# Block 0 of a fused expert-MLP, layer-norm and gated low-rank kernel: another order of loads, casts and Gram steps

## The diff under test

x of block 0 is loaded in two column halves, the second behind the first cut of `wi_raw`. VectorE casts that first cut; GpSimd casts all four cuts of `wo_hi` and takes its first Gram factor behind them. TensorE does the products of up tiles 0 and 1 interleaved, with the Gram products among them, and starts with 7 instead of 9 warm-up matmuls. One Gram step stands in the up phase of block 0, five in that of blocks 1 to 3, and the normalisation behind the last step comes after all eight `h_low` of block 3.

```diff
-        WARM = 9
+        WARM = 7
-        GS_UNITS = ((0, 2, 4, 7), (1, 3, 5, 7), (1, 3, 5, 7), (0, 2, 4, 6))
-        gs_places = [(0, "start", 0)]
+        GS_UNITS = ((5,), (0, 2, 3, 5, 7), (0, 2, 3, 5, 7), (0, 2, 4, 6, 7))
+        gs_places = []
@@ sync
-            sp.dma_start(xr[:, 0:TB, :], x_v[:, 0:TB, :]).then_inc(x_in[0], 16)
-            sp.dma_start(UV[:, 0, :, :], U.rearrange("(k p) r -> p k r", p=P)).then_inc(uv_in, 16)
+            sp.dma_start(xr[:, 0:TB, 0:P], x_v[:, 0:TB, 0:P]).then_inc(x0_in, 16)
...
                 sp.dma_start(wi_raw[:, :, cut], wi_of(0)[:, :, cut]).then_inc(wi_in[c], 16)
                 if c == 0:
+                    sp.dma_start(xr[:, 0:TB, P:H], x_v[:, 0:TB, P:H]).then_inc(x_in[0], 16)
@@ gpsimd
+            pool.wait_ge(wo_in[0], 16)
+            for c in range(WC):
+                finish(g.tensor_copy(wo_cut(wo_hi, 0, c), wo_raw[:, c * KCUT:(c + 1) * KCUT, :]), wo0_hi)
             gs_factor(0)
-            gs_next(0, "start", 0)
@@ scalar
+            act.dma_start(UV[:, 0, :, :], U.rearrange("(k p) r -> p k r", p=P)).then_inc(uv_in, 16)
             act.dma_start(UV[:, 1, :, :], V.rearrange("(k p) r -> p k r", p=P)).then_inc(uv_in, 16)
...
             tx_evac(0, 0)
-            w0_part(0)
             tx_evac(0, 1)
-            w0_part(1)
             act.wait_ge(setup_pe, 1)
             nc.scalar.activation(biT[:], misc[:, 0:B * NI], ACT.Copy).then_inc(setup_act, 1)
+            w0_part(1)
             w0_part(2)
@@ vector
-            dve.wait_ge(gram_pe, 1)
-            v.tensor_copy(gram[:], dn[0][0:2 * R, 0:R])
-            link(v.tensor_copy(gs[:, 0:R], dn[0][0:2 * R, 0:R]))
-            gs_spread(0)
-            gs_outer(0)
-
+            dve.wait_ge(wi_in[0], 16)
+            v.tensor_copy(wi_cut(wi_hi, 0, 0), wi_raw[:, :, 0:WCUT]).then_inc(wi00_hi, 1)
             tx_rest(0, 0)
-            dve.wait_ge(wi0_hi, 1)
+            dve.wait_ge(wi00_hi, 1)
             wi_rest(0, 0, wi0_lo)
             tx_rest(0, 1)
-            gs_step(0)
...
-                    if blk == 0 and 2 <= it < 2 + WC:
-                        if it == 2:
-                            dve.wait_ge(wo_in[0], 16)
-                        c = it - 2
-
-                        v.tensor_copy(wo_cut(wo_hi, 0, c), wo_raw[:, c * KCUT:(c + 1) * KCUT, :])\
-                         .then_inc(wo0_hi, 1)
                     h_low(u)
...
+                    if blk == 0 and it == 3:
+                        dve.wait_ge(gram_pe, 1)
+                        v.tensor_copy(gram[:], dn[1][0:2 * R, 0:R])
+                        link(v.tensor_copy(gs[:, 0:R], dn[1][0:2 * R, 0:R]))
+                        gs_spread(0)
+                        gs_outer(0)
...
-                    if blk == NB - 1 and it == NI - 2:
-                        dve.wait_ge(norms_in, 1)
-                        v.tensor_tensor(gs_d[:], gs_ne[:], eye2[:], ALU.mult).then_inc(norm_done, 1)
-                    if blk == NB - 1 and it == NI - 1:
-                        dve.wait_ge(norm_done, 1)
-                        v.reduce_sum(gs_dn[:], gs_d[:], axis=AX_X).then_inc(norm_done, 1)
...
+                if blk == NB - 1:
+                    dve.wait_ge(norms_in, 1)
+                    v.tensor_tensor(gs_d[:], gs_ne[:], eye2[:], ALU.mult).then_inc(norm_done, 1)
+                    dve.wait_ge(norm_done, 1)
+                    v.reduce_sum(gs_dn[:], gs_d[:], axis=AX_X).then_inc(norm_done, 1)
...
+                    v.transpose(LnT[:], Ln[:]).then_inc(alg_dve, 1)
@@ tensor
             keep_warm(WARM)
             x_transposes(0, 0)
-            pe.wait_ge(uv_in, 32)
-            for m in range(2):
-                for k in range(KH):
-                    last = nc.tensor.matmul(dn[0][m * R:(m + 1) * R, 0:R], UV[:, m, k, :], UV[:, m, k, :],
-                                            start=(k == 0), stop=(k == KH - 1))
-            last.then_inc(gram_pe, 1)
+            up_product(0, 0, HH, True, False)
+            up_product(1, 0, HH, True, False)
             x_transposes(0, 1)
             pe.wait_ge(bi_in, 32)
             nc.tensor.transpose(misc[:, 0:B * NI], bi_sb[:], ident[0:B * NI, 0:B * NI])\
               .then_inc(setup_pe, 1)
+            for part in (HL, LH):
+                for u in (0, 1):
+                    up_product(u, 0, part, False, False)
+            pe.wait_ge(uv_in, 32)
+            for m in range(2):
+                for k in range(KH):
+                    last = nc.tensor.matmul(dn[1][m * R:(m + 1) * R, 0:R], UV[:, m, k, :], UV[:, m, k, :],
+                                            start=(k == 0), stop=(k == KH - 1))
+            last.then_inc(gram_pe, 1)
+            for u in (0, 1):
+                for part in (HH, LH, HL):
+                    up_product(u, 1, part, False, part is HL)
 
             for blk in range(NB):
                 for it in range(NI):
-                    up_unit(blk * NI + it)
+                    if blk > 0 or it > 1:
+                        up_unit(blk * NI + it)
```

More of the change, by code:

```diff
@@ L170, in cond_seq_kernel @@
         wi0_lo = sem("wi0_lo")
+        wi00_hi = sem("wi00_hi")
+        x0_in = sem("x0_in")
         wo0_hi = sem("wo0_hi")
@@ L283, in _ @@
                              src.rearrange("(a n) -> a n", a=1)).then_inc(bias_in, 16)
-            sp.wait_ge(wi0_hi, WC)
+            sp.wait_ge(wi0_hi, WC - 1)
             sp.wait_ge(wi0_lo, WC)
@@ L676, in _ @@
             v.tensor_scalar(bo_sgn[:], ident[0:2, 1:2], -2.0, 1.0, ALU.mult, ALU.add)
-            dve.wait_ge(gram_pe, 1)
-            v.tensor_copy(gram[:], dn[0][0:2 * R, 0:R])
-            link(v.tensor_copy(gs[:, 0:R], dn[0][0:2 * R, 0:R]))
-            gs_spread(0)
-            gs_outer(0)
+            dve.wait_ge(wi_in[0], 16)
+            v.tensor_copy(wi_cut(wi_hi, 0, 0), wi_raw[:, :, 0:WCUT]).then_inc(wi00_hi, 1)
             tx_rest(0, 0)
-            dve.wait_ge(wi0_hi, 1)
+            dve.wait_ge(wi00_hi, 1)
             wi_rest(0, 0, wi0_lo)
             tx_rest(0, 1)
-            gs_step(0)
             for c in (1, 2):
-                dve.wait_ge(wi0_hi, c + 1)
+                dve.wait_ge(wi0_hi, c)
                 wi_rest(0, c, wi0_lo)
@@ L705, in _ @@
                         bo_split()
+                    if blk == 0 and it == 3:
[4 more added lines that the diff above has]
+                        gs_outer(0)
                     if blk == 0 and it + 3 < WC:
-                        dve.wait_ge(wi0_hi, it + 4)
+                        dve.wait_ge(wi0_hi, it + 3)
                         wi_rest(0, it + 3, wi0_lo)
@@ L721, in _ @@
                         w1_rest(blk * WC - 1)
-                    if blk == NB - 1 and it == NI - 2:
-                        dve.wait_ge(norms_in, 1)
-                        v.tensor_tensor(gs_d[:], gs_ne[:], eye2[:], ALU.mult).then_inc(norm_done, 1)
-                    if blk == NB - 1 and it == NI - 1:
-                        dve.wait_ge(norm_done, 1)
-                        v.reduce_sum(gs_dn[:], gs_d[:], axis=AX_X).then_inc(norm_done, 1)
[L729 to L735, removed]
+                if blk == NB - 1:
[3 more added lines that the diff above has]
+                    v.reduce_sum(gs_dn[:], gs_d[:], axis=AX_X).then_inc(norm_done, 1)
+                    dve.wait_ge(norm_done, 2)
+                    v.reciprocal(gs_rn[:], gs_dn[:]).then_inc(norm_done, 1)
+                    dve.wait_ge(norm_done, 3)
+                    v.tensor_scalar(Ln[:], gs[:, R:2 * R], gs_rn[:], None, ALU.mult)\
+                     .then_inc(norm_done, 1)
+                    dve.wait_ge(norm_done, 4)
+                    v.transpose(LnT[:], Ln[:]).then_inc(alg_dve, 1)
                 if blk + 1 < NB:
@@ L823, in x_transposes @@
             def x_transposes(blk, k):
-                pe.wait_ge(x_in[blk], 16)
+                pe.wait_ge(x0_in if (blk, k) == (0, 0) else x_in[blk], 16)
                 if blk >= 1:
@@ L857, in last_transposes @@
                     last.then_inc(th_done, 1)
+            HH, HL, LH = (wi_hi, xT_hi), (wi_hi, xT_lo), (wi_lo, xT_hi)
             def up_unit(u):
                 blk, it = divmod(u, NI)
-                b, s = blk // BPS, blk % 2
                 if it >= NI - 2:
@@ L872, in up_unit @@
                     pe.wait_ge(g_act, 2)
-                cut = slice(it * P, (it + 1) * P)
[L874 to L889, removed]
@@ L890, in up_unit, with up_product @@
-                last.then_inc(up_done, 1)
+                order = [(0, HH), (0, HL), (1, HH), (0, LH), (1, LH), (1, HL)]
+                for n, (k, part) in enumerate(order):
+                    up_product(u, k, part, n == 0, n == len(order) - 1)
+            def up_product(u, k, part, first, final_one):
+                blk, it = divmod(u, NI)
+                b, s = blk // BPS, blk % 2
+                cut = slice(it * P, (it + 1) * P)
+                w, xs = part
+                if it == 0:
+                    pe.wait_ge(tx_lo if xs is xT_lo else tx_hi, KH * blk + k + 1)
```

(18 more changed lines are left out.)

## The computation

```python
h = gelu(einsum('bsh,bhi->bsi', x, Wi[idx]) + bi[idx], approximate=False)   # 256 -> 1024
r = einsum('bsi,bih->bsh', h, Wo[idx]) + bo[idx] + x                        # 1024 -> 256
y = (r - mean) * rsqrt(var + 1e-12) * gamma[idx] + beta[idx]
# second layer
basis = gram_schmidt(U) @ gram_schmidt(V).T        # U, V: 256 x 32, 32 columns, one after the other
gate = sigmoid(relu(mean_s(y) @ w1.T + b1) @ w2.T + b2) * sigmoid(score)
out = y + gate * ((y @ basis) @ basis.T[:, :32] @ resp_w.T + resp_b + safety_bias)
```

## Where the time went without the edit

| what | value |
|---|---|
| time, median of 3 runs | 133.7 us (131.97 to 133.74) |
| profiled execution, own time | 132.0 us |
| its span | 130.2 us |
| PE busy | 121.8 us (94%) |
| DVE busy | 97.1 us (75%) |
| ACT busy | 72.7 us (56%) |
| POOL busy | 68.4 us (53%) |
| mean granted TensorE clock | 0.995 |

### Its profile

How to read it: one execution, slowest core, us unless ns; L and a number is a source line. 1 busy time by engine, 2 the same in 40 slices (tenths; PEclk the granted TensorE clock), 3 DMA queues, 4 the chain that set the end, 5 groups by cost and what they waited for, 6 DMA issues and landing times.

```text
span 130.2 us, 2448 instructions
## 1 busy us (share of the span) xinstructions
PE 121.8 (94%) x773; PEld 106.1 (81%) x773; DVE 97.1 (75%) x323; ACT 72.7 (56%) x158; POOL 68.4 (53%) x127
## 2 busy tenths in 40 slices
PE   5989997799999999999999999999999999999950
PEld 5958886699988899999888999988889679796830
DVE  3089899975999998668898966776594649888471
ACT  4079985555239979872999644339892050222230
POOL 6258646067886765788875658876460200121030
PEclk9999999999999999999999999999999999999997
DMA  1799999982000000000000000000000000134036
GB/s 54 212 279 315 189 122 286 351 247 102 5 5 0 0 0 0 5 0 3 0 0 0 5 0 0 0 0 5 0 3 0 0 0 0 48 118 161 0 115 207
DMA packets 9709, 9.24 MB, mean 71 GB/s; under 512 B 1674, under 2 KB 9442, under 8 KB 9698
## 3 DMA queue, kind: packets, MB, share of 16 engines
q1 hardware_dynamic: 9426, 9.06, 24.6%
q10 hardware_dynamic: 272, 0.03, 0.2%
HBM read 7.00 MB, written 2.10 MB: 70 GB/s over the span
## 4 chain that ended last, share of the span: by engine, by line
PE 70%; DVE 17%; POOL 7%; issue 3%; ACT 0%; POOLq 0%; DVEq 0%
PE dn L925 29%; PE up L888 16%; PE tp L888 6%; PE up L821 4%; DVE xr L660 4%; PE misc L888 3%; POOL gs_n L336 3%; DVE h_lo L590 2%; PE tp L844 2%; PE tp L829 2%; DVE proj L645 2%; PE dn L910 2%; POOL gs_ne L337 2%; POOL rstd L345 2%; POOL gs_f L340 1%
## 5 line engine op out<-in xcount | busy, mean ns | idle before, releaser
L336 POOL TENSOR_TENSOR gs_n<-gs_row,half_pos 64x1 f32<-64x1 f32 x32 | 25.0, 782 | 25.1 <-DVE gs_row L553 24.6
L925 PE MATMUL dn<-wo_lo,h_hi 128*128 128x256 f32 x128 | 33.4, 292 | 0.1
L925 PE MATMUL dn<-wo_hi,h_hi 128*128 128x256 f32 x128 | 32.6, 284 | 0.9 <-DVE wo_hi L701 0.9
L925 PE MATMUL dn<-wo_hi,h_lo 128*128 128x256 f32 x128 | 32.5, 288 | 0.6 <-DVE h_lo L590 0.6
L925 PEld LDWEIGHTS dn<-wo_hi,h_hi 128*128 128x128 f32 x128 | 22.7, 189 | 1.5 <-ACT h_hi L401 1.1
L925 PEld LDWEIGHTS dn<-wo_lo,h_hi 128*128 128x128 f32 x128 | 22.7, 190 | 1.3 <-issue 1.3
L925 PEld LDWEIGHTS dn<-wo_hi,h_lo 128*128 128x128 f32 x128 | 22.4, 190 | 1.4 <-DVE h_lo L590 0.8
L345 POOL TENSOR_TENSOR rstd<-ve,half_neg 128x1 f32<-128x1 f32 x16 | 9.3, 584 | 21.6 <-DVE ve L617 20.4
L340 POOL TENSOR_TENSOR gs_f<-gs_ne,neg_two 64x1 f32<-64x1 f32 x31 | 18.6, 600 | 2.6
L888 PE MATMUL up<-xT_hi,wi_hi 128*128 128x512 f32 x40 | 15.7, 392 | 0.3 <-ACT wi_hi L437 0.3
L888 PE MATMUL up<-xT_lo,wi_hi 128*128 128x512 f32 x40 | 15.8, 395 | 0.1
(11 more groups left out here) (159 smaller groups left out, 242.3 us busy)
## 6 DMA issues: line engine op xcount, KB each, us to landing
xr<-in_x SPq DMA_DIRECT2D x4, 512.0 KB, 8.0
wo_raw<-in_L_cond_Wo SPq DMA_DIRECT2D x2, 1024.0 KB, 6.0
out<-xr SPq DMA_DIRECT2D x8, 256.0 KB, 2.2
wi_raw<-in_L_cond_Wi SPq DMA_DIRECT2D x4, 256.0 KB, 3.3
wi_raw<-in_L_cond_Wi SPq DMA_DIRECT2D x1, 1024.0 KB, 6.9
gb<-in_L_cond_gamma SPq DMA_DIRECT2D x2, 128.0 KB, 4.9
gb<-in_L_cond_beta SPq DMA_DIRECT2D x2, 128.0 KB, 6.6
w_sb<-in_L_cond_gate_w SPq DMA_DIRECT2D x1, 64.0 KB, 6.4
```

The costliest lines, as they stand in the source:

```text
L336: finish(g.tensor_tensor(gs_n[:, i:i + 1], d, half_pos[0:2 * R, :], ALU.pow))
L925: last = nc.tensor.matmul(dn[d % 2][:, 0:H], h[:, k, cut], w[:, b, k, :], start=False, stop=(n == len(order) - 1))
```

## Timing with the edit

New time over old: 1.0606, so slower.

| | before | changed |
|---|---|---|
| time, median of 6 runs each | 132.71 us (131.97 to 133.74) | 141.11 us (139.23 to 142.98) |
| ratio to before | 1 | 1.0606, 95% interval 1.0546 to 1.0667 |
| span of the profiled execution | 130.2 us | 140.0 us |
| PE, DVE, ACT, POOL busy, us | 121.8, 97.1, 72.7, 68.4 | 126.0, 96.4, 72.1, 68.5 |
| mean granted TensorE clock | 0.995 | 0.956 |

The changed kernel is 6% slower. Its profiled execution took 141.72 us and is one of the longer ones; the ratio leaves such runs out, and the shorter ones had spans of 137.5 to 139.0 us at a mean clock of 0.970 to 0.982.

A forecast was written before the change was run, and what follows sets the result against it. ScalarE and VectorE together bound the kernel up to the end of down tile 0, then TensorE until its last down tile, then a VectorE chain; -1.3 + 1.0 = -0.3 us from 133.7, likeliest 133.1 us, range 131.0 to 135.0.

The forecast's parts named there:

- ten steps fit into 24.6 us: Blocks 1 to 3: ten Gram steps, 2.2 us each back to back, fit, with delays covered by TensorE's slack.
- The strongest rival that the prediction named: GpSimd casts well under 1 us each, last step overlapping the down tile: 130.8 us; chance of over 2% faster 0.13.
- Block 0 was to gain 1.3 us: Block 0: VectorE loses four casts and four Gram steps but waits for the first factor; gain 1.3 us, 0 to 2.4.
- estimated 1.26 us: Block 0: time of each GpSimd cast, taken from its one operation of that size; four casts last till 18.2 us.
- TensorE was to wait 1.0 us for LnT: End of block 3: step, power, add and small operations end at 101.7 us; TensorE waits 1.0 us, all passed on.
- let the last step follow the last h_lo at once: End of block 3: the last step (0.5 us) comes after the last h_lo, which ended at 99.1 us.

## Looking back

### Why the prediction was wrong

The prediction was no change, 133.1 us with 131.0 to 135.0; the kernel became 6% slower (medians 132.71 and 141.11 us, ratio 1.0606). The main cause: the change moves Gram steps out of block 0 and packs ten instead of nine into blocks 1 and 2 and five instead of three into block 3. The steps are one chain over GpSimd and VectorE, and where they are packed so densely the chain, not TensorE, sets the time. With nothing but the moved steps the kernel took 140.72 us, against 132.20 for the kernel before in the same session; with 27 instead of 31 steps, that is nine, nine and three, the otherwise unchanged new kernel took 133.17 us, and TensorE's idle time in blocks 1 to 3 was gone. Of the 9.8 us between the profiled executions 4.3 were lost in blocks 1 and 2, and 5.5 at the wait for LnT and in the slower clock behind it.

- The prediction let ten steps fit into 24.6 us because steps back to back take 2.2 us each, with TensorE's slack for the rest: this is the step that failed. 2.2 us is what a step takes in an undisturbed stretch only. Counted from one block's fourth down tile to the next block's, ten steps took 26.8 us in block 1 and 27.4 in block 2; in a down phase a step took 2.76 us, and between the first and second place of an up phase lay 4.35 us, since VectorE waited 1.48 us for an rstd queued behind a Gram factor. With that one step of blocks 1 and 2 placed one tile earlier the kernel took 138.92 us, and block 1's ten steps still took 25.3 us. The lag piled up from block 1 to block 2: 0.7 us lost in block 1, 3.6 in block 2 (TensorE waiting for h_lo, and for a copy of the transposed rows on ScalarE that comes behind VectorE). The margin was visible beforehand: 10 times 2.2 is 22.0 against 24.6, or 0.26 us a step, and the trace of the kernel before already held steps of 2.76 us in its down phases. The strongest rival that the prediction named lay on the side of a faster kernel.
- Block 0 was to gain 1.3 us, between 0 and 2.4. In the profiled execution of the changed kernel it gained 0.13: TensorE was idle for 1.7 us before its first product, then ran at half clock (1.2 instead of 2.4 GHz) for 3.4 us, and the gelus started at 12.26 us. Three other kernels with the same order of block 0 ended it 1.50 us earlier than the kernel before (the one with a constant for rstd), 1.40 earlier (the one with one step moved, gelus from 10.70 us) and 0.30 later (the one with 27 steps). So the 1.3 us are within what executions show, and not confirmed as a typical gain. One reason given was off: GpSimd's casts took 0.76 us each and not the estimated 1.26 us, so VectorE waited only 0.2 us for the first factor. With 12 warm-up matmuls block 0 ended 1.0 us sooner than in the changed kernel, and the time was about the same (140.44 us): what block 0 gains is not passed on.
- TensorE was to wait 1.0 us for LnT, all of it passed on: the mechanism was right, the size was not. The product that takes LnT came 6.7 us later than before, and it started 3.15 us after the down tile around it instead of 0.68, a loss of 2.5 us. The forecast let the last step follow the last h_lo at once. It waited another 0.8 us for its factor, and the last h_lo itself ended 0.27 us ahead of that down tile instead of 0.84. The cause lies in block 3 alone, not in the lag from the blocks ahead: 4.33 us pass between its first two steps, as in the kernel before, and the three behind them follow at 2.2 us each. TensorE's wait was 2.4 us in four kernels with these five steps (the changed one, the moved steps alone, 12 warm-up matmuls, one step moved), whatever the lag was.
- Not in the sum at all: after the 2.4 us of idle TensorE the granted clock was half from 107.4 to 114.2 us, and the stretch up to the next down tile became 3.1 us longer (10.4 for 7.3 us). In the other three kernels with this wait it was 1.7 to 2.9 us longer.

What stays open: the kernel with only the wait for LnT taken away was not run, nor a placing of ten steps that costs nothing, nor ten steps with the places otherwise even. So number and place are told apart only by the step that was moved. Whether ten steps can be made to fit is not shown.

### What to carry to other kernels

A serial side chain that is placed by hand in another engine's program has a budget of its own: count its links per block at the duration that they have in each phase, with what shares their queue, not at that of the best stretch, and compare with the block's length before moving links from a slow stage to the steady ones. Once such a chain is the slowest, work saved ahead of it is lost: block 0 ended 1.67 us sooner with the moved steps alone, and the kernel was 6.9% slower. Ask of every place in an in-order program what is queued ahead of the value that is waited for just behind it.

### What the runs showed of the hardware

- With the power for rstd (0.56 us) taken off GpSimd's queue and a constant written instead, the next operation on it became slower: the power on 64x1 took 1.58 instead of 0.59 us beside VectorE's two-input operations, and the kernel took 142.50 us. Beside operations of the same kinds it had taken 0.59 us when it came straight behind rstd's power; why it differs is open.
- Four casts of 128x512 on GpSimd took 757 ns each, against 409 ns on VectorE in the kernel before; the two-input add of the same size on GpSimd had taken 1264 ns.
- Short idle stretches of TensorE can cost more than themselves: in the changed kernel's profiled execution 1.7 us idle were followed by 3.4 us at half clock, 2.4 us idle by 6.8 us. It is not the same in each execution: after 1.6 us idle in block 0 the kernel with one step moved kept the full clock. In the same kernel 1.3 us of idle time in block 2 came just ahead of a stretch with a granted clock of 0.59 from 80 to 84 us.
- A granted clock of 1.00 does not prove that products run at full speed: in the kernel with 27 steps two products of 128x512 at 9.2 us took 1.22 us together with the clock at 1.00, as long as at 0.50 in the changed kernel, and 0.73 us in the kernel with one step moved.
